# Opening of a two-stage attention kernel rebuilt: late weights, group-value row statistics, first pair by columns

## The edit

- The loads of `v`, `g` and `o` leave the stream of statistics tiles and follow its last tile; a fourth load there brings x of pair 1 into a buffer of its own, `x_second`, where pair 1 is normalised in place. The weight of `o` is transposed inside the first pair's body.
- The last two of the 64 tiles are summed by one `bn_aggr` on VectorE and one matmul instead of through GpSimd. The rows of scale and shift are kept as 32 group values.
- The row statistics of the first pair come from 32 group means and squares per row, taken of raw x during tiles 50 to 54, and are finished with eleven small VectorE operations once scale and shift are known.
- The first pair is normalised, transposed, multiplied, drained and stacked by column, column 0 first (`first_affine`, `first_z`, `run_first`, `first_hi`, `first_lo`, `stack_column`); the stacking DMAs, now of half the size, are issued by SP, GpSimd and ScalarE. `q` of pair 1 is drained into `second_q`.
- The idle matmuls (`keep_warm`) go from 36 and 6 to 16 and 8.

The diff, cut to its core:

```diff
-    WEIGHT_TILES = (16, 20, 24, 28, 36)
+    WEIGHT_TILES = (16, 20)
+    TAIL_TILES = 2
+    HEAD_TILES = STAT_TILES - TAIL_TILES
+    FIRST_TILES = (50, 51, 52, 53)
...
+        second_q = [sb(f"second_q{part}", [P, NM, 2 * S], F32R) for part in range(2)]
...
+        def stack_column(eng, n, i, g):
+
+            stack, parts = (qs[0], (0, 0, 1)) if n == "q" else (ks[0], (0, 1, 0))
+            eng.wait_ge(s_drained[n], i + 1)
+            for at, part in enumerate(parts):
+                dst = stack[32 * at:32 * at + 32, :, i * S:(i + 1) * S].rearrange("p (m g) t -> p m g t", g=4)[:, :, g, :]
+                eng.dma_start(dst.bitcast(F32), stage[n, part][32 * g:32 * g + 32, :, i * S:(i + 1) * S].bitcast(F32))\
+                   .then_inc(s_first_stack[n, i, g], 16)
 
...
+            load_weight("v")
+            load_weight("g")
+            sp.dma_start(x_second[:, :, :, :], x_cols[:, :, 2:4, :]).then_inc(s_x_second, 16)
+            load_weight("o")
...
-            load_x(1)
-            sp.wait_ge(s_drained["q"], 2)
-            stack_group(sp, "q", 0, 0, s_stack[0][0])
-            stack_group(sp, "q", 0, 1, s_stack[0][1])
-            sp.wait_ge(s_drained["k"], 2)
-            stack_group(sp, "k", 0, 0, s_stack[0][0])
-            stack_group(sp, "k", 0, 1, s_stack[0][1])
-            stack_group(sp, "k", 0, 2, s_stack[0][2])
+            stack_column(sp, "q", 0, 0)
+            stack_column(sp, "k", 0, 0)
+            stack_column(sp, "k", 0, 2)
+            stack_column(sp, "k", 0, 3)
...
-            for j in range(STAT_TILES):
+            for j in range(HEAD_TILES):
                 moments(j)
...
-
+                    weight_lo(i, "qk"[i])
+                if j == FIRST_TILES[2]:
+                    pool.wait_ge(s_first_dev, 1)
+                    nc.gpsimd.tensor_tensor(xn[:, :, :], xn[:, :, :], xn[:, :, :], ALU.mult).then_inc(s_first_dev, 1)
+
+            pool.wait_ge(s_bo_kept, 1)
+            weight_lo(2, "v")
             pool.wait_ge(s_gn_var, 1)
-            nc.gpsimd.tensor_tensor(gn_rstd[:, :], gn_var[:, :], minus_half[:, 0:1], ALU.pow)\
-                     .then_inc(s_gn_rstd, 1)
-            pool.wait_ge(s_bo_kept, 1)
+            nc.gpsimd.tensor_tensor(gn_rstd[:, :], gn_var[:, :], minus_half[:, 0:1], ALU.pow).then_inc(s_gn_rstd, 1)
+
+            def wide(row, rows):
+                return row[:, :].unsqueeze(1).unsqueeze(3).to_broadcast([P, rows, GROUPS, GC])
+
+            def first_affine(i):
+
+                y = xn[:, :, :].rearrange("p (q i) (g c) -> p q i g c", i=2, c=GC)[:, :, i]
+                x0 = xt[:, :, :, :].rearrange("p q i (g c) -> p q i g c", c=GC)[:, :, i]
+                pool.wait_ge(s_gn_rows, 1)
+                nc.gpsimd.tensor_tensor(y, x0, wide(scale_row, NQ), ALU.mult).then_inc(s_first_affine, 1)
+                pool.wait_ge(s_gn_rows, 2)
+                pool.wait_ge(s_first_affine, 2 * i + 1)
+                nc.gpsimd.tensor_tensor(y, y, wide(shift_row, NQ), ALU.add).then_inc(s_first_affine, 1)
...
-            make_rstd(0)
+            first_affine(0)
+            pool.wait_ge(s_first_sum, 1)
+            nc.gpsimd.tensor_tensor(row_rstd[:, :], first_sum[:, :], minus_half[:, :], ALU.pow).then_inc(s_first_rstd, 1)
+            first_affine(1)
+            weight_lo(3, "g")
+            second_affine()
             pool.wait_ge(s_ones_set, 64)
-            pool.wait_ge(s_drained["q"], 2)
-            stack_group(pool, "q", 0, 2, s_stack_pool[2])
+            stack_column(pool, "q", 0, 1)
             make_rstd(1)
-            stack_group(pool, "q", 0, 3, s_stack_pool[3])
-            pool.wait_ge(s_drained["k"], 2)
-            stack_group(pool, "k", 0, 3, s_stack_pool[3])
+            stack_column(pool, "q", 0, 2)
+            stack_column(pool, "q", 0, 3)
+            stack_column(pool, "q", 1, 2)
+            stack_column(pool, "k", 1, 2)
+            stack_column(pool, "q", 1, 3)
+            stack_column(pool, "k", 1, 3)
...
+            first_hi("zt", 0)
+            first_hi("q", 0)
+            first_hi("k", 0)
+            first_hi("zt", 1)
+            act.wait_ge(s_ones_set, 64)
+            stack_column(act, "k", 0, 1)
+            first_hi("g", 0)
+            first_hi("q", 1)
+            first_hi("k", 1)
+            act.wait_ge(s_gn_rows, 2)
+            keep_wide(gn_scale_row, scale_row)
+            keep_wide(gn_shift_row, shift_row)
+            first_hi("g", 1)
             drain_hi("zt", 0, 1, 1)
...
+            x_first = xt[:, :, :, :].rearrange("p q i (g c) -> p (q i) g c", c=GC)
+            y_first = xn[:, :, :].rearrange("p r (g c) -> p r g c", c=GC)
+            for j in range(STAT_TILES - 1):
+                tile_stats(j)
                 if j == MASK_TILE:
                     dve.wait_ge(s_mask_loaded, 16)
                     link(nc.vector.tensor_scalar(keep[:, :, :], mask_bias[:, :, :], 0.0, None, ALU.is_gt))
                     nc.vector.tensor_scalar(mask_bias[:, :, :], keep[:, :, :], -MASKED, MASKED, ALU.mult, ALU.add)\
                              .then_inc(s_mask_made, 1)
+                elif j == FIRST_TILES[0]:
+                    dve.wait_ge(s_x, 16)
+                    link(nc.vector.tensor_reduce(first_mean[:, :, :], x_first, X, ALU.add))
+                    link(nc.vector.tensor_scalar(first_mean[:, :, :], first_mean[:, :, :], 1.0 / GC, None, ALU.mult))
+                elif j == FIRST_TILES[1]:
+                    nc.vector.tensor_tensor(y_first, x_first, first_mean[:, :, :].unsqueeze(3).to_broadcast([P, NQ * 2, GROUPS, GC]),
+                                            ALU.subtract).then_inc(s_first_dev, 1)
+                elif j == FIRST_TILES[3] + 1:
+                    dve.wait_ge(s_first_dev, 2)
...
-            dve.wait_ge(s_moments_summed, STAT_TILES)
-            link(nc.vector.tensor_reduce(gn_moments[:, :], psum[:, 6:8, 64:64 + STAT_VALUES], X, ALU.add))
-            link(nc.vector.tensor_tensor(gn_var[:, :], gn_moments[:, 0:1], gn_moments[:, 0:1], ALU.mult))
-            link(nc.vector.scalar_tensor_tensor(gn_var[:, :], gn_moments[:, 1:2], GN_EPS, gn_var[:, :], ALU.add, ALU.subtract))
+            dve.wait_ge(s_moments_summed, HEAD_TILES)
+            nc.vector.tensor_reduce(gn_moments[:, :], psum[:, 6:8, 64:64 + STAT_VALUES], X, ALU.add).then_inc(s_head_summed, 1)
+            tile_stats(STAT_TILES - 1)
+            dve.wait_ge(s_stat_used, STAT_TILES)
+            link(nc.vector.bn_aggr(tail_mv[:, :], gn_stats[:, HEAD_TILES:STAT_TILES, :, :].rearrange("p t n s -> p (t n s)")))
+            link(nc.vector.tensor_tensor(tail_moments[:, 0:1], tail_mv[:, 0:1], gn_pilot[:, :], ALU.subtract))
+            nc.vector.scalar_tensor_tensor(tail_moments[:, 1:2], tail_moments[:, 0:1], tail_moments[:, 0:1], tail_mv[:, 1:2],
+                                           ALU.mult, ALU.add).then_inc(s_tail_moments, 1)
+            dve.wait_ge(s_tail_summed, 1)
+            link(nc.vector.tensor_tensor(gn_total[:, :], psum[:, 6, 128:130], gn_moments[:, :], ALU.add))
+            link(nc.vector.tensor_tensor(gn_var[:, :], gn_total[:, 0:1], gn_total[:, 0:1], ALU.mult))
+            link(nc.vector.scalar_tensor_tensor(gn_var[:, :], gn_total[:, 1:2], GN_EPS, gn_var[:, :], ALU.add, ALU.subtract))
             nc.vector.tensor_scalar(gn_var[:, :], gn_var[:, :], GN_EPS, None, ALU.max).then_inc(s_gn_var, 1)
-            link(nc.vector.scalar_tensor_tensor(gn_minus[:, :], gn_pilot[:, :], -1.0, gn_moments[:, 0:1],
-                                                ALU.mult, ALU.subtract))
...
+            def over_rows(row):
+                return row[:, :].unsqueeze(1).to_broadcast([P, NQ * 2, GROUPS])
+
+            def over_groups(col):
+                return col[:, :].unsqueeze(2).to_broadcast([P, NQ * 2, GROUPS])
+
+            link(nc.vector.tensor_tensor(first_mean[:, :, :], first_mean[:, :, :], over_rows(scale_row), ALU.mult))
+            link(nc.vector.tensor_tensor(square_row[:, :], scale_row[:, :], scale_row[:, :], ALU.mult))
+            link(nc.vector.tensor_tensor(first_mean[:, :, :], first_mean[:, :, :], over_rows(shift_row), ALU.add))
+            link(nc.vector.tensor_reduce(first_sum[:, :], first_mean[:, :, :], X, ALU.add, negate=True))
+            link(nc.vector.tensor_tensor(first_m2[:, :, :], first_m2[:, :, :], over_rows(square_row), ALU.mult))
+            link(nc.vector.scalar_tensor_tensor(first_dev[:, :, :], over_groups(first_sum), 1.0 / GROUPS, first_mean[:, :, :],
+                                                ALU.mult, ALU.add))
+            link(nc.vector.tensor_scalar(row_minus[:, :], first_sum[:, :], 1.0 / GROUPS, None, ALU.mult))
+            link(nc.vector.tensor_tensor(first_dev[:, :, :], first_dev[:, :, :], first_dev[:, :, :], ALU.mult))
+            link(nc.vector.scalar_tensor_tensor(first_dev[:, :, :], first_m2[:, :, :], 1.0 / GC, first_dev[:, :, :],
+                                                ALU.mult, ALU.add))
```

(163 more changed lines are left out.)

242 lines of the change are left out of this document (155 added, 87 removed).

## What the kernel has to compute

```python
# x: (1, 256, 256, 256) float32; 32 groups of 8 channels; attention along axis 1, 8 heads of 32
def gn(v):    # mean and variance of a group over both image axes and its 8 channels
    g = v.reshape(B, H, W, 32, 8)
    return ((g - mean(g, (1, 2, 4))) / sqrt(var(g, (1, 2, 4)) + 1e-5)).reshape(v.shape)
m = gn(x)
n = (m - mean(m, -1)) * rsqrt(var(m, -1) + 1e-5) * ln_w + ln_b     # over the 256 channels of a token
q, k, v = n @ wq.T, n @ wk.T, n @ wv.T                              # split into 8 heads
gate = sigmoid(n @ wg.T + bg)
a = softmax(where(mask, q @ k.T / sqrt(32), -1e9))                  # per column and head, 256 x 256
x = x + ((a @ v) * gate) @ wo.T + bo
```

## Where the time went without the edit

| what | before |
|---|---|
| time, median of 3 runs | 758.21 us (756.77 to 758.38) |
| the profiled execution's span | 757.4 us, slowest of 8 cores (742.6 to 757.4) |
| PE / PEld busy | 609.1 us (80%) / 520.8 us (69%) |
| DVE / ACT / POOL busy | 558.1 (74%) / 244.7 (32%) / 432.6 (57%) us |
| mean granted clock, die 0 / die 1 | 0.980 / 0.962 |
| DMA | 156.22 MB, mean 206 GB/s |
| chain that ended last | PE 44%, DMA queue of SP 19%, DMA 19%, DVE 5% |

### Profiler output for the unedited kernel

How to read it: one execution, slowest core, us unless ns; L and a number is a source line. 1 busy time by engine, 2 the same in 40 slices (tenths; PEclk the granted TensorE clock), 3 DMA queues, 4 the chain that set the end, 5 groups by cost and what they waited for, 6 DMA issues and landing times.

```text
span 757.4 us, 16247 instructions; the slowest of 8 cores (742.6 to 757.4 us)
## 1 busy us (share of the span) xinstructions
PE 609.1 (80%) x5029; PEld 520.8 (69%) x5029; DVE 558.1 (74%) x1130; ACT 244.7 (32%) x317; POOL 432.6 (57%) x437
## 2 busy tenths in 40 slices
PE   0184665554458699999999999999999999999985
PEld 0184554444456578888888878878888778788764
DVE  4876777877756567786777877978878868787754
ACT  0000211000002144444444545544444444444422
POOL 2121222211113347877878888878888787794572
PEclk9999999999998688888889999999999999999979
DMA  8999999999913483655848669578587585775722
GB/s 276 343 335 342 329 335 339 333 342 347 323 46 92 110 219 93 188 130 161 214 118 213 160 172 240 143 188 217 140 221 189 141 213 139 188 184 129 209 77 74
DMA packets 65128, 156.22 MB, mean 206 GB/s; under 512 B 10115, under 2 KB 16426, under 8 KB 56842
## 3 DMA queue, kind: packets, MB, share of 16 engines
q1 hardware_dynamic: 59126, 151.44, 69.0%
q10 hardware_dynamic: 5488, 2.56, 1.2%
q0 software_dynamic: 432, 1.18, 0.7%
HBM read 93.82 MB, written 10.47 MB: 138 GB/s over the span
## 4 chain that ended last, share of the span: by engine, by line
PE 44%; SPq 19%; DMA 19%; DVE 5%; issue 4%; POOL 3%; ACT 2%; ACTq 0%; POOLq 0%; DVEq 0%
PE psum L1099 13%; DMA xs<-x_groups 13%; SPq L313 11%; PE psum L1136 7%; PE psum L1159 7%; PE psum L1120 5%; SPq L292 5%; PE psum L1110 4%; PE psum L1174 3%; DMA ks<-stage_k 3%; POOL key_sums L553 3%; PE psum L1190 2%; DMA qs<-shift 2%; SPq L300 2%; PE psum L1091 2%
## 5 line engine op out<-in xcount | busy, mean ns | idle before, releaser
L827 DVE TENSOR_REDUCE psum<-psum 128x2 f32<-128x512 f32 x256 | 165.0, 690 | 67.0 <-PE psum L1136 66.1
L765 DVE BATCH_NORM_STATS2 gn_stats<-xs 128x6 f32<-128x512 f32 x256 | 158.1, 681 | 55.2 <-DMA xs<-x_groups 54.8
L553 POOL TENSOR_TENSOR key_sums<-probs 128x1024 f32<-128x1024 f32 x62 | 147.9, 2386 | 62.6 <-ACT probs L618 62.5
L618 ACT ACTIVATE probs<-psum 128x1024 f32<-128x1024 f32 x128 | 131.3, 1027 | 117.0 <-PE psum L1159 117.0
L1136 PE MATMUL psum<-ks,qs 97*128 97x256 f32 x512 | 90.5, 300 | 12.5 <-DMA ks<-stage_k 9.8
L1031 PE MATMUL psum<-tile_dev,mean_weight 128*128 128x8 f32 x128 | 36.4, 358 | 77.5 <-POOL tile_square L476 77.5
L1136 PEld LDWEIGHTS psum<-ks,qs 97*128 97x128 f32 x512 | 79.4, 204 | 22.6 <-issue 17.6
L1159 PE MATMUL psum<-qs,ks 99*128 99x256 f32 x512 | 86.5, 294 | 4.8 <-DMA qs<-shift 3.1
L1031 PEld LDWEIGHTS psum<-tile_dev,mean_weight 128*128 128x128 f32 x128 | 32.8, 317 | 82.1 <-issue 82.1
L474 POOL TENSOR_SCALAR tile_dev<-gn_stats,gn_pilot 128x8 f32<-128x8 f32 x64 | 19.8, 309 | 109.0 <-DVE gn_stats L765 98.0
L1159 PEld LDWEIGHTS psum<-qs,ks 99*128 99x128 f32 x512 | 73.8, 202 | 7.3 <-issue 6.9
(11 more groups left out here) (149 smaller groups left out, 1382.6 us busy)
## 6 DMA issues: line engine op xcount, KB each, us to landing
xs<-x_groups SPq DMA_DIRECT2D x64, 1024.0 KB, 28.3
ks<-stage_k SPq DMA_DIRECT2D x189, 128.0 KB, 3.4
qs<-stage_q SPq DMA_DIRECT2D x186, 128.0 KB, 2.4
xt<-x_own SPq DMA_DIRECT2D x16, 512.0 KB, 5.7
xb<-x_own SPq DMA_DIRECT2D x16, 512.0 KB, 4.1
rsum_all<-rsum_rows SPq DMA_DIRECT2D x31, 256.0 KB, 3.2
out<-xb SPq DMA_DIRECT2D x15, 512.0 KB, 4.2
rsum_rows<-rsum ACTq DMA_DIRECT2D x31, 64.0 KB, 2.6
```

The lines of the kernel that those rows point to most:

```text
L553: nc.gpsimd.tensor_tensor(key_sums[:, m, :, :], probs[:, m, 0, :, :], probs[:, m, 1, :, :], ALU.add)\
L618: nc.scalar.activation(probs[:, unit // 2, unit % 2, :, :].rearrange("p g q -> p (g q)"), scores.rearrange("p b n -> p (b n)"), ACT.Exp).t ...
L765: last = nc.vector.bn_stats(gn_stats[:, j, n, :], xs[:, j % STAT_BUFFERS, n * STAT_CHUNK:(n + 1) * STAT_CHUNK])
L827: nc.vector.tensor_reduce(neg_max[:, :, unit + 4 * h], sm_psum[:, h, :].rearrange("p (q k) -> p q k", q=NQ), X, ALU.max, negate=True).then ...
```

## Measured

Change in run time: -0.61%.

| what | before | after |
|---|---|---|
| time, median of 8 runs each | 754.12 us (750.05 to 758.38) | 749.49 us |
| ratio of the undisturbed runs, 95% interval | | 0.9939 [0.9909, 0.9968] |
| the profiled execution's span | 757.4 us (cores 742.6 to 757.4) | 746.9 us (cores 736.7 to 746.9) |
| PE / DVE / POOL busy | 609.1 / 558.1 / 432.6 us | 591.9 / 563.7 / 448.7 us |
| mean granted clock, die 0 / die 1 | 0.980 / 0.962 | 0.984 / 0.983 |

The kernel became faster by 0.61%, 4.6 us of 754.12 us, where 11 us had been forecast. The time before is now a median of eight runs; ahead of the change it was one of three, 758.21 us.

What follows compares the result with a forecast made beforehand. DMA (98% busy, 332 GB/s) bounds the statistics, TensorE the steady state; only the opening changes. Savings of 2.4 + 1 + 5.5 + 3 - 1, about 11 us, from 758.2 give 747 us, range 741.5 to 753.5 us.

Steps and rivals of the forecast that it cites:

- the three weights that leave the statistics stream: Statistics stream: 0.79 MB less to load at 332 GB/s, saving 2.4 us.
- summing the last two tiles directly: End of the statistics: summing on VectorE should save about 1 us.
- the way from `gn_rstd` to the first transposes: Opening after the root: short row operations replace two passes over `xn`; 11.7 us becomes 6 us, 5.5 less.
- The first transposes: Opening, TensorE: they should start about 9 us earlier.
- the waits for stacking: TensorE's 6.5 us wait for `ks`: half-size transfers, column 0 first and three issuing engines save about 3 us.
- more transfers and their issue: First pair's stacking: 48 transfers instead of 24, and GpSimd's queued behind other work, give back 1 us.
- GpSimd's work on x of pair 1: Opening, GpSimd: 4.8 us of work, behind which its own stacking transfers queue.
- the more numerous transfers would hold the second column's scores: Opening, weaker way to end slower: stacking transfers queue up; no size of its own, slower overall had chance 0.07.
- nearly all of TensorE's work stays: Whole kernel: what counts is when TensorE gets the first pair's work and how often it waits before steady state.
- The feared way to be slower, a longer stretch at clock 0.81: Denser opening stretches the low clock by some 150 us, costing 13 us, giving 760 us; slower overall had chance 0.07.

## Afterwards

### Why the range held and the sum did not

The main cause of the measured outcome, 4.6 us instead of 11 us, is the place of two drains, the steps that move the `k` product of pair 1 out of PSUM. The change rebuilt the opening so that the first score products start 9.6 us earlier (239.0 us against 248.6 us, medians of the cores), and it also put ScalarE's and VectorE's drains of `k` of pair 1 behind the first exponentials and maxima. TensorE's `v` product needs the bank that `k` occupies, and waits 5.6 us on every core. With only this order put back the waits are gone and the ninth exponential, the first of pair 1, comes 7.6 us sooner after `gn_rstd`, the reciprocal root of the group variance; with only this order put into the kernel before, it waits the same 5.6 us and is 0.66% slower (763.41 us against 758.09 us).

Point by point:

- The forecast took 2.4 us for the three weights that leave the statistics stream. Right: the statistics ended 2.0 us earlier, and 2.6 to 3.1 us later again when the loads were put back.
- It took 1 us for summing the last two tiles directly. Missed: from the end of the statistics to `gn_rstd` both kernels take 3.7 us. The operations that fell away were replaced by others, and one of these, a 128x1 product, takes 0.88 us instead of 0.16 us, because GpSimd works on the low part of `v` from 213.58 to 214.85 us beside it. With the weights loaded in the stream again that GpSimd operation was over 1 us before it, and the product took 0.16 us on all eight cores.
- It took 5.5 us off the way from `gn_rstd` to the first transposes, from 11.7 us to 6 us. This is the largest error of a term that was in the sum: the runs have 11.2 us, 0.6 us less. The first transposes started 2.7 us earlier in all (226.3 us against 229.1 us), where about 9 us had been forecast. The eleven small VectorE operations and the power took 6.5 us by themselves (217.69 to 224.14 us), more than the whole way was to take, and then `z` of one column 2.3 us, though `z` of both had taken 1.38 us. A part of it is that GpSimd was given the normalisation, and its 1.07 us operations run beside the VectorE chain: 0.84 us for an operation whose twin takes 0.30 us, 1.02 us for one on 32 values, 2.31 us for `z`. With GpSimd held until `z` was done, `z` took 0.73 us and the transposes came 1.2 us sooner. These three collisions cost some 2.9 us (an estimate: 2.31 - 0.73, 0.84 - 0.30, and 1.02 less the 0.2 us of a copy of 32 values), so the way would be 8.3 us without them: the other 2.3 us of the error is a chain priced too low even with GpSimd out of the way. The Trainium skill, SBUF — State Buffer, section SBUF: two separate sides, says that VectorE and GpSimd share one pair of ports under an exclusive lock, which a VectorE operation needs when it runs in a two-port mode or, against a GpSimd operation that reads SBUF, when it has two inputs in SBUF, and that whichever of the two comes second stands still for the whole of the other's instruction. The trace agrees: the 128x1 product, with its inputs in SBUF, ends 0.02 us behind the GpSimd operation (213.99 + 0.88 and 213.58 + 1.27 us), and the sum just before it, with one input in PSUM, took 0.17 us from 213.72 us, in the middle of the same GpSimd operation.
- It took 3 us off the waits for stacking. Right in direction and too small: the waits for transfers ahead of the score products fell from 7.2 us to 2.6 us, and the column order brought the first scores 12.6 us behind the first transposes instead of 19.7 us. But 3.2 us of that were only a change of order: TensorE now does the `v` and `g` products of the second column behind the first scores (1.6 and 1.7 us on core 0), and the lead of 9.6 us at the first scores is 6.4 us at the first exponential (260.1 us against 266.5 us).
- It subtracted 1 us for more transfers and their issue. Nothing on the path shows that cost by itself. GpSimd's work on x of pair 1, which it put at 4.8 us, took 3.95 us. That the more numerous transfers would hold the second column's scores did not show as a wait of TensorE: the waits for stacking that remain stand before the first column's scores.
- It missed one term, the drains of `k`, which cost 5.6 us, and with it the fall of the clock behind TensorE's waits: mean granted clock 0.93 in the changed kernel from 228 to 300 us, 0.97 with the drains first. The prediction said that nearly all of TensorE's work stays, and looked only at when it gets that work; it did not follow the changed order of ScalarE's queue. The Trainium skill, PSUM — Partial Sum Buffer, section Engine vs sequencer instructions, says that the queues of ScalarE, VectorE and GpSimd are strictly first in, first out; the trace agrees, each `stage_k` drain starting as the exponential ahead of it ends (the exponential at 260.11 us for 1.02 us, the drain at 261.03 us).
- The feared way to be slower, a longer stretch at clock 0.81, did not come: in the profile after no core has less than 0.96 between 300 and 340 us, and all have 1.00 from 340 to 700 us. Nor did the kernel before have it in its second profile.

So the lead is 2.1 us at `gn_rstd`, 2.7 us at the first transposes, 9.6 us at the first scores, 6.4 us at the first exponential, and at the ninth only 1.4 us (296.4 us against 297.8 us; 0.9 us by the means of the cores). What the changed kernel gained beyond, by the profiles 3 to 8 us behind the ninth exponential, had no term in the forecast either, and its cause is open; waits for transfers that are 2 to 3 us shorter are a part of it. That the time fell inside the range of 741.5 to 753.5 us owes something to this, and to luck: the time before settled at 754.12 us, and on the 758.21 us from which the forecast started, the measured ratio gives 753.6 us, just outside.

With both faults mended, the drains in their old order and GpSimd held back, the kernel took 743.33 us, ratio 0.9825 [0.9774, 0.9876], 13 us less. That is near the 11 us forecast, but not by the forecast's terms: from `gn_rstd` to the ninth exponential it is 7.4 to 7.8 us shorter than the kernel before, the weights give some 2 us, and the rest lies behind, in the part whose cause is open.

### What to carry to other kernels

When an opening is reordered, follow every buffer round its whole ring before adding up what starts earlier: which engine frees it, and what stands ahead of that step in the engine's own order. A drain behind an exponential that itself waits for the engine in need of the drained bank makes that engine wait for both, here 2.8 us each time. And work handed to GpSimd to run beside a chain of short VectorE operations is not free for that chain: price the chain from a stretch where both engines run, or hold GpSimd back until the short chain is done. An earlier first product is a lead only as far as no work was moved behind it.

### What the runs showed of the hardware that was not expected

- A VectorE operation on 32 values per partition took 1.01 us, and one on a single value 0.88 us, beside GpSimd tensor operations of 1.07 and 1.27 us; the latter took 0.16 us where no GpSimd operation ran beside it. A sum with one input in PSUM took 0.17 us beside GpSimd as well.
- TensorE's clock: in the six profiles whose order of the opening left the 5.6 us of waits in or kept the long wait for stacking, the mean granted clock from 228 to 300 us was 0.85 to 0.93; in the two without them 0.97. On core 0 of the changed kernel it was half (0.50, 1.2 GHz) from the end of the first 2.8 us wait until 275 us, and full (2.4 GHz) before that wait; with the drains of `k` first the same core kept the full clock there:

```profile
256.00:262.00 6.00, 3.73 (x19) 2.87 (x18) 2.86 (x11) 2.29 (x3) 3.40 (x7) 1.00 0.44 103
262.90:275.00 12.10, 9.29 (x41) 9.03 (x42) 3.93 (x7) 1.61 (x3) 2.36 (x1) 0.50 0.68 164
```
```profile
262.90:275.00 12.10, 10.75 (x70) 9.66 (x70) 8.69 (x19) 5.61 (x7) 6.06 (x8) 1.00 0.75 181
```
